# The sum of the mask bit planes moved into the TensorE array as shifted 8-bit floats, in a prologue put in another order

### What does this kernel compute?

```python
def _L1_ffn_ref(x, pos_masks, neg_masks, bits, scale):
    coeffs = jnp.exp2(bits.astype(jnp.float32))
    digits = pos_masks.astype(jnp.float32) - neg_masks.astype(jnp.float32)
    W = jnp.einsum('k,koi->oi', coeffs, digits) / scale      # masks: 8 planes of 512 x 512
    return jnp.einsum('bti,oi->bto', x, W)
...
x = x + _L0_ffn_ref(_L0_cond_ref(x, ...), ...)
x = x + _L1_ffn_ref(_L1_cond_ref(x, itok_B_0_7, W, Wr, A, B), pos_masks, neg_masks, bits, scale)
x = x + _L2_ffn_ref(_L2_cond_ref(x, ...), ...)
x = x + _L3_ffn_ref(_L3_cond_ref(x, ...), ...)
```

### What was edited?

The mask planes are laid out so that 8 planes of 16 rows lie on the 128 partitions, and TensorE reads the bytes themselves as 8-bit floats: one product with a 128x32 matrix `bitw` sums 8 planes of 32 output rows. A byte of 1 is shifted left by three bits first, in place, by four DVE operations on 128x2048 32-bit words, so that it is a normal number; the weights `bitw` carry the factor 2 to the 6th that makes up for it. The sums `w2` stand ahead of the convolution kernels' product on TensorE. The three large GpSimd operations of the prologue are gone or on DVE, the products for `M1` and `BW` stand between the steps of chunk 0, the split of the adapter rows and of most weights stands in the first pair, the last layer's weight is made in the last pair, without its trip to memory and back, and a chunk's Toeplitz tiles are loaded ahead of its x, which comes in four parts.

```diff
-        planes = mid(0, 32, u8).rearrange("p (i s k n) -> p i s k n", i=KD, s=2, k=8)
-
-        halves = [BGF[:, 0:4 * D], stage[2].rearrange("p k n -> p (k n)"),
-                  stage[3].rearrange("p k n -> p (k n)")] + [
-                      w[:, :, :, :].rearrange("p s k n -> p (s k n)").bitcast(fp32) for w in (M1, Wqk, Wc)] + [
-                          mid(0, 8), mid(8, 8)]
-        planes16 = [a.bitcast(bf16).rearrange("p (k n) -> p k n", k=8) for a in halves]
+        planes = mid(0, 32, u8).rearrange("p (s g n) -> p s g n", s=2, g=32)
...
+        w3s = [w[:, :, :].rearrange("p k n -> p (k n)").bitcast(fp32).rearrange("p (k n) -> p k n", k=2)
+               for w in (w1q, w3q)]
+        WEIGHTS = ((Wrf[:, :, :], A1W[:, :, :, 128:AW]), (a1s, A1W[:, :, :, 0:128]), (stage[1], Wc), (stage[0], Wqk),
+                   (a2s, A2), (stage[2], Wf), (bms, Bm))
...
+            for i in range(2):
+                half = slice(16 * i, 16 * i + 16)
+                sp.dma_start(planes[:, 0, half], masks_p[:, half]).then_inc(sem["masks"][i], 16)
+                sp.dma_start(planes[:, 1, half], masks_n[:, half]).then_inc(sem["masks"][i], 16)
...
-            sp.dma_start(planes[:, :, 0], masks_p).then_inc(ld["masks"], 16)
...
-            load_toeplitz(0, first=True)
-
+            load_toeplitz(0, (0, 1), first=True)
             sp.wait_ge(sem["wq_tr"], KD)
             sp.dma_start(stage[0], WqkT.rearrange(kp, p=128)).then_inc(ld["wqk"], 16)
+            load_toeplitz(0, (2, 3), first=True)
             sp.wait_ge(sem["wq_tr"], 2 * KD)
-            sp.dma_start(stage[1], W3T.rearrange(kp, p=128)).then_inc(ld["w3t"], 16)
-            sp.wait_ge(sem["sw_ps"], 1)
+            sp.dma_start(stage[1], WcT.rearrange(kp, p=128)).then_inc(ld["wc"], 16)
+            sp.wait_ge(sem["m1_ps"], KD)
             sp.dma_start(bms, BmT).then_inc(ld["bm"], 16)
...
-            sp.wait_ge(sem["w2_ps"], 2)
-            sp.dma_start(wcn, Wc1.rearrange(kp, p=128)).then_inc(ld["wcn"], 16)
...
-            sp.wait_ge(sem["w3_hi"], KD)
-            sp.wait_ge(sem["w3_lo"], KD)
-            sp.dma_start(w3d.rearrange("p (s k n) -> p s k n", s=NP, k=KD), W3s).then_inc(sem["w3_saved"], 16)
-            load_x(1)
-            load_toeplitz(1)
-            with sp.Fori(2, NCH) as c:
+            with sp.Fori(1, NCH) as c:
+                load_toeplitz(c, (0, 1))
                 load_x(c)
-                load_toeplitz(c)
+            sp.wait_ge(sem["gelu_ready"], NCH * NJ)
+            sp.dma_start(lb3[:, :], loraBT).then_inc(ld["lb3"], 16)
+            sp.dma_start(la3[:, :], loraA).then_inc(ld["la3"], 16)
+            sp.wait_ge(sem["g2_ready"], NCH * KD)
+            for i in range(2):
...
-            pl.wait_ge(ld["cst"], 16)
-            pl.wait_ge(sem["kargs"], 1)
-            G.tensor_tensor(MAG, bc(aa, [128, T, 64], 2), bc(cst[:, C_M:C_M + 64], [128, T, 64], 1),
-                            ALU.mult).then_inc(sem["mag_ready"], 1)
-
-            pl.wait_ge(sem["as_hi"], 1)
-            G.tensor_tensor(asn16[:, 1], asn, asn16[:, 0], ALU.subtract).then_inc(sem["as_lo"], 1)
-
-            pl.wait_ge(ld["masks"], 32)
-            pl.wait_ge(sem["big_args"], 1)
-            G.tensor_copy(planes16[0], planes[:, 0, 0]).then_inc(sem["numbers_p"], 1)
-
...
+            for m in range(4, 16):
                 adapters(m)
-            act.wait_ge(ld["masks"], 32)
-            numbers(1, 0), numbers(0, 1)
-            adapters(10), adapters(11), adapters(12), adapters(13)
+            act.wait_ge(sem["w2_bits"], 1)
+            for i in range(KD):
+                act.wait_ge(sem["w2_ps"], i + 1)
+                A(W2T[:, i, :], ZB[i][:, :], Cp, scale=rscl).then_inc(sem["w2_ready"], 1)
 
             for i in range(2):
                 act.wait_ge(sem["k_ready"], i + 1)
                 A(Ksb[:, 16 * i:16 * i + 16, :], YB[i][0:QN, :].rearrange("p (h r) -> p h r", h=16), Cp, scale=2.0
                   ).then_inc(sem["k_copied"], 1)
             rounded_weight(0)
-            adapters(14), adapters(15)
             integer_weight(0)
             act.wait_ge(sem["sw_ps"], 1)
             A(sw1[:, :], U[:, :], Cp).then_inc(sem["sw_row"], 1)
-
-            numbers(1, 1)
             rounded_weight(1)
-            numbers(2, 0)
-
+            integer_weight(1)
+            def split_hi(n):
+                full, split = WEIGHTS[n]
+                act.wait_ge(ARRIVED[n], 16)
+                A(split[:, 0], full, Cp, scale=SW).then_inc(sem["w_hi"], 1)
+            def m1_hi(k):
+                act.wait_ge(sem["m1_ps"], k + 1)
+                A(M1[:, 0, k, :], ZB[k][:, :], Cp, scale=SM1).then_inc(sem["m1_hi"], 1)
+            def adapter_rows_hi():
+                act.wait_ge(sem["bg_gathered"], 16 * HC)
+                act.wait_ge(sem["kd_written"], 32)
+                for g in range(HC):
+                    A(BG[:, 0, g, :], bgs[:, g], Cp, scale=SW).then_inc(sem["bg_hi"], 1)
+            def last_weight_hi(k):
+                act.wait_ge(sem["w3_sum"], k + 1)
+                A(W3[:, 0, k], w3s[k // 2][:, k % 2], Cp).then_inc(sem["w3_hi"], 1)
...
+                if first:
+                    split_hi(2), adapter_rows_hi()
+                exponent(c)
+                if first:
+                    split_hi(3), split_hi(4)
+                gated_hi(c)
                 x2_hi(c)
+                if first:
+                    split_hi(5), split_hi(6)
                 if with_next:
...
+            v.wait_ge(sem["kargs"], 1)
+            TT(MAG, bc(aa, [128, T, 64], 2), bc(cst[:, C_M:C_M + 64], [128, T, 64], 1), Mu).then_inc(sem["mag_ready"], 1)
...
+            v.wait_ge(sem["as_hi"], 1)
+            TT(asn16[:, 1], asn, asn16[:, 0], Su).then_inc(sem["as_lo"], 1)
+            link(TS(csi.bitcast(i32), itf[:, I_BITS:I_BITS + 1], 127.0 + 6.0, 8388608.0, A, Mu))
+            v.wait_ge(ld["vec"], 16)
+            step(V.reciprocal(rscl, scl))
+            step(TS(bitw, cst[:, C_W2:C_W2 + 128].rearrange("p (v n) -> p v n", v=4), csi, None, Mu))
+            own()
+            V.memset(nothing, 0.0).then_inc(sem["w2_bits"], 1)
+            for i in range(2):
+                v.wait_ge(sem["masks"][i], 32)
+                for s in range(2):
+                    part = planes[:, s, 16 * i:16 * i + 16].rearrange("p g n -> p (g n)").bitcast(i32)
+                    TS(part, part, 3, None, ALU.logical_shift_left).then_inc(sem["shifted"], 1)
             step(TS(lmask[:, :], cst[:, C_REV:C_REV + D], itf[:, I_LEN:I_LEN + 1], None, ALU.is_lt))
...
-            v.wait_ge(ld["vec"], 16)
-            step(TS(csi.bitcast(i32), itf[:, I_BITS:I_BITS + 8], 127.0, 8388608.0, A, Mu))
-            link(V.reciprocal(rscl, scl))
-            for k in range(8):
-                step(TS(powers[:, k], ident, csi[:, k:k + 1], None, Mu))
-                step(TS(minus[:, k], ident, csi[:, k:k + 1], -1.0, Mu, Mu))
+            clipped_weight(0)
             step(TS(id16[:, :], ident, SBD, None, Mu))
             step(V.tensor_copy(idb[:, :], ident))
-            own()
-            V.memset(nothing, 0.0).then_inc(sem["w2_powers"], 1)
-
-            v.wait_ge(sem["k_copied"], 2)
-            STT(Ksb[:, :, RN - 1], prm[0:QN, S_D:S_D + 32], cst[0:QN, C_DQ:C_DQ + 1],
-                Ksb[:, :, RN - 1], Mu, A).then_inc(sem["k_final"], 1)
-            clipped_weight(0)
             for i in range(KD):
                 step(TS(gx[:, i, :], ident, wsc[:, i:i + 1], None, Mu))
             own()
             V.memset(nothing, 0.0).then_inc(sem["sw_diag"], 1)
+            v.wait_ge(sem["k_copied"], 2)
+            STT(Ksb[:, :, RN - 1], prm[0:QN, S_D:S_D + 32], cst[0:QN, C_DQ:C_DQ + 1],
+                Ksb[:, :, RN - 1], Mu, A).then_inc(sem["k_final"], 1)
...
+                if first:
+                    w_lo(2), adapter_rows_lo()
+                if not with_next:
+                    scaled_lora()
...
+                if first:
+                    w_lo(3), w_lo(4)
+                if not with_next:
+                    last_weight(0), last_weight(1)
...
+            def w2(i):
+                if i == 0:
+                    pe.wait_ge(sem["w2_bits"], 1)
+                if i % 2 == 0:
+                    pe.wait_ge(sem["shifted"], i + 2)
+                pe.wait_ge(sem["ag_drained"], 13 + i)
+                for n in range(4):
+                    for g in range(4):
+                        last = mm(ZB[i][32 * g:32 * g + 32, :], bitw[:, n, :],
+                                  planes[:, n // 2, 8 * i + 2 * g + n % 2, :].bitcast(f8), n == 0, n == 3)
+                last.then_inc(sem["w2_ps"], 1)
+            def m1(k):
+                if k == 0:
+                    pe.wait_ge(sem["w2_ready"], KD)
+                    pe.wait_ge(ld["wcn"], 16)
+                    pe.wait_ge(sem["wq_drained"], KD)
+                for m in range(KD):
+                    last = mm(ZB[k][:, :], wcn[:, m, 128 * k:128 * k + 128], W2T[:, m, :], m == 0, m == KD - 1)
```

(207 more changed lines are left out.)

82 lines of the change are left out of this document (18 added, 64 removed).

### Where does the old version spend its time?

How to read it: one execution, slowest core, us unless ns; L and a number is a source line. 1 busy time by engine, 2 the same in 40 slices (tenths; PEclk the granted TensorE clock), 3 DMA queues, 4 the chain that set the end, 5 groups by cost and what they waited for, 6 DMA issues and landing times.

```text
span 500.1 us, 8244 instructions
## 1 busy us (share of the span) xinstructions
PE 434.0 (87%) x3291; PEld 236.4 (47%) x3304; DVE 346.1 (69%) x755; ACT 205.4 (41%) x287; POOL 78.8 (16%) x80
## 2 busy tenths in 40 slices
PE   0225977699879999999999999999997899999996
PEld 0225533244534646454555544565534455445553
DVE  7999587689559876778976777988576833334333
ACT  3595968716702456312266231254531243221110
POOL 3420126130212031001122001104740000000000
PEclk9999989799989999999999999999999999999999
DMA  8940657120660000042000025000120000011122
GB/s 274 407 154 5 190 204 228 53 76 10 201 216 4 3 1 0 1 169 85 3 2 1 2 72 180 0 0 0 35 90 1 1 1 1 0 43 63 71 80 84
DMA packets 19407, 37.66 MB, mean 75 GB/s; under 512 B 2576, under 2 KB 4656, under 8 KB 18992
## 3 DMA queue, kind: packets, MB, share of 16 engines
q1 hardware_dynamic: 18224, 34.87, 20.2%
q0 software_dynamic: 1152, 2.36, 1.7%
HBM read 31.90 MB, written 5.32 MB: 74 GB/s over the span
## 4 chain that ended last, share of the span: by engine, by line
PE 68%; DVE 20%; DMA 6%; issue 3%; ACT 2%; SPq 0%; DVEq 0%
PE out L1085 32%; PE out L1078 8%; PE row L1085 8%; PE row L1147 7%; DMA toeplitz<-s_kernels 5%; PE misc L1085 5%; PE row L1078 4%; PE turned L1078 2%; DVE mid L830 2%; DVE mid L829 2%; DVE mid L940 2%; DVE BG L678 1%; DVE qT L802 1%; ACT mid L478 1%; PE misc L1078 1%
## 5 line engine op out<-in xcount | busy, mean ns | idle before, releaser
L1085 PE MATMUL out<-mid,M 128*128 128x512 f16 x192 | 44.3, 379 | 2.8 <-DVE M L1042 1.5
L459 ACT ACTIVATE row_tiles<-row_tiles,cst,small 128x512 f32<-128x512 f32 x32 | 25.9, 810 | 47.8 <-DVE small L784 47.7
L1085 PE MATMUL row<-row_tiles,X 128*128 128x512 f16 x192 | 44.4, 379 | 1.1 <-DVE X L945 1.1
L1085 PE MATMUL out<-mid,Wc 128*128 128x512 f16 x192 | 43.3, 379 | 1.6 <-DVE mid L893 1.6
L1085 PE MATMUL out<-mid,Wf 128*128 128x512 f16 x192 | 43.7, 379 | 0.0
L1085 PE MATMUL out<-Wqk,mid 128*128 128x512 f16 x192 | 43.1, 379 | 0.2 <-DVE mid L913 0.2
L1147 PE MATMUL row<-toeplitz,x_in_chunk 128*64 128x512 f32 (+3 forms) x256 | 37.6, 447 | 5.8 <-DMA toeplitz<-s_kernels 5.8
L1062 DVE SCALAR_TENSOR_TENSOR toeplitz<-row,toeplitz 128x512 f16<-128x512 f32 x16 | 11.1, 692 | 37.0 <-ACT toeplitz L623 37.0
L359 POOL TENSOR_TENSOR row_tiles<-row_tiles,b_row 128x512 f32<-128x512 f32 x16 | 20.7, 1296 | 77.5 <-DVE row_tiles L819 77.4
L1147 PEld LDWEIGHTS row<-toeplitz,x_in_chunk 128*64 128x64 f32 x256 | 18.1, 140 | 26.7 <-issue 21.1
L1085 PEld LDWEIGHTS out<-mid,M 128*128 128x128 f16 x192 | 17.8, 98 | 26.7 <-DVE mid L849 5.8
(11 more groups left out here) (268 smaller groups left out, 853.6 us busy)
## 6 DMA issues: line engine op xcount, KB each, us to landing
toeplitz<-s_kernels SPq DMA_DIRECT2D x16, 512.0 KB, 4.6
x_in_chunk<-xT SPq DMA_DIRECT2D x4, 1024.0 KB, 6.3
out<-mid SPq DMA_DIRECT2D x16, 256.0 KB, 2.4
X<-w SPq DMA_DIRECT2D x2, 1024.0 KB, 15.3
mid<-masks_p SPq DMA_DIRECT2D x1, 2048.0 KB, 14.4
mid<-masks_n SPq DMA_DIRECT2D x1, 2048.0 KB, 18.8
Wf<-AsN SPq DMA_DIRECT2D x1, 1024.0 KB, 8.1
X<-WqkT SPq DMA_DIRECT2D x1, 1024.0 KB, 7.8
```

Of the source, the lines that this page charges most:

```text
L459: A(YM[:, j, :], YM[:, j, :], Id, bias=magic, scale=scale[:, j:j + 1]).then_inc(done, 1)
L1085: last = P.matmul(o, lhsT(a), rhs(b), start=start and n == 0, stop=stop and n == NP)
```

### What were the times without the change?

| | |
|---|---|
| median of 3 runs (lowest, highest) | 500.64 us (499.64, 502.82) |
| the profiled execution, its span | 501.96 us, 500.1 us |
| busy: TensorE, DVE, ScalarE, GpSimd | 434.0, 346.1, 205.4, 78.8 us |
| first 50 us, TensorE and DVE busy | 13.7 and 45.2 us |
| 50 to 100 us, TensorE and DVE busy | 38.7 and 34.8 us |
| 100 to 150 us, TensorE and DVE busy | 45.5 and 34.7 us |
| 150 to 200 us, TensorE and DVE busy | 49.9 and 40.8 us |
| 300 to 400 us, TensorE and DVE busy | 93.7 and 77.9 us |
| granted TensorE clock, mean | 0.982 |
| the low halves of M1 and BW, for which the first pair waits, end at | 126.3 us |
| DVE waits for the first gate logits of pair 0 until | 137.2 us |

### Faster or slower?

Run time went down by 3.0%.

The changed kernel takes 485.7 us in the median (484.98 to 486.44, 4 runs) against 500.14 us before. The ratio is 0.970, with a 95% interval of 0.966 to 0.975: faster, by 14.4 us.

The account below looks back on a forecast made before the run. Until about 126 us a chain alternating DVE and TensorE was taken as the bound (DVE at the start), then TensorE. Terms +7 - 17 - 8 - 4 + 5 + 2 = -15 us gave about 485 us, range 475 to 495 us.

Parts of the forecast that it names:

- The sums leave the chain: -17 us: In the first chunk: weight sums between its steps, 4.96 and 6.15 us among them, leave the chain; about 17 us saved.
- M1 between the steps: -8 us: In the first chunk: the 13.73 us of M1 products move between the steps, where DVE works; 8 us saved.
- The first convolution starts 7 us later: At the start: the kernels' last correction stands behind the first weight's rounding and clipping; start about 60 us, not 53.5 us.
- DVE's gains against its new work: At the start: dropping GpSimd's large operations gives DVE about 10 us; shifts and two operations taken over cost about 10 us.
- The wait for the Toeplitz tile goes: -4 us: Second chunk's convolution: its wait for the Toeplitz tile, loaded only at 132.89 us, goes; about 4 us saved.
- Splits moved into the first pair: +5 us: First pair: splitting adapter rows and three large weights, some 14 us of DVE work, moves in; 5 us given back.
- Last-layer work in the tail: +2 us: In the tail: last-layer work costs 2 us.
- the ten us of new work on DVE: At the start: four shifts and two operations DVE takes over, 1.2 to 2.3 us each, together about 10 us.

### Why the prediction came out at the right time, with two of its steps wrong

The forecast was 485 us and the measured time is 485.7 us. That close a match is luck: the terms of the sum were off in both directions, and the errors nearly cancelled. The first convolution started 5.5 us earlier than forecast and the stages behind the first pair came out about 5 us better, while the first chunk gained about 9 us less.

**The main cause.** Before, the products for M1 and BW, 17.3 us of TensorE time, stood bare behind the first chunk, because the plane sums that they need were spread through that chunk. The sums now come ahead of the chunk: the array reads the bytes directly, in 5.15 us, without the eight conversions that each held ScalarE or GpSimd for about 3.6 us. So M1 and BW can stand between the chunk's steps, where TensorE waits for DVE. With the M1 and BW products alone put back behind the chunk, the kernel took 496.1 us, 10.4 of the 14.4 us. The place alone is not enough either: with M1 and BW between the steps and work of the old sums' size there too, the kernel took 500.7 us.

**"The sums leave the chain: -17 us" was the step that failed.** Taking the sums out brings nothing by itself. With M1 and BW behind the chunk, about 15 us of work of the old sums' size between the steps made 495.5 us, and none 496.1 us. The two longest of the four sums, 4.96 and 6.15 us, were on the chain of waits, but two things take their place when such work goes. TensorE waits for DVE longer: it was idle for 18.6 us of the chunk's steps instead of 10.8 us. And its granted clock falls, to a mean of 0.64 instead of 0.93, so the remaining products took 33.6 us instead of about 25 us. No run took the work out and held the clock, so what the step would bring there stays open.

**"M1 between the steps: -8 us" came out at -10.4 us, but only because the sums were gone.** With work of the sums' size between the steps, moving M1 and BW there made the kernel slower, 500.7 us after 495.5 us. Sums and M1 were counted as two gains, -25 us together, but they compete for the same gaps. With M1 and BW between them the steps have 10.9 us of idle time left at a clock of 0.86, and with both loads 11.3 us at 0.88, so the second load is paid in full. Chunk 0 became 15.6 us shorter, of which about 3.6 us is the last layer's low-rank product, which moved into the last pair.

**"The first convolution starts 7 us later" was wrong: it starts 1.5 us later.** The half of this step that weighed DVE's gains against its new work held. Without the three GpSimd operations, DVE won 10.4 us (4.98 to 1.24, 3.48 to 0.18 and 3.57 to 0.23 us for three operations that ran beside them), the four shifts of the mask bytes took 1.22 us each, and the factors of the convolution kernels were ready at 39.6 us instead of 40.5 us. What I missed is that DVE had filled the time to 46.8 us before with 16 small multiplications for the old sums, which are gone. The rounding starts at 43.27 us, each clip follows its rounding by 0.7 us, and the last correction to the convolution kernels comes at 47.7 us, 0.9 us later than before and not 7 us.

The page "SBUF — State Buffer" of the Trainium skill, section "Who interferes with whom", says that DVE and GpSimd share a port pair under an exclusive lock, which some DVE operations take, `tensor_scalar` among them, so that the one that comes second waits for the other's whole instruction. The trace agrees: before, DVE's 4.98 us `tensor_scalar` began at 15.91 us and ended at 20.89 us, 1.1 us behind the end of a GpSimd operation at 19.80 us, and without GpSimd beside it takes 1.24 us.

**"The wait for the Toeplitz tile goes: -4 us" held.** The 2.88 us in pair 0 is gone, and the first half of chunk 1's convolution behind it, which took 5.90 us at a granted clock of 0.76, takes 4.53 us at 1.00: 4.3 us together. The next two pairs lost waits of 1.04 and 0.91 us as well, which the sum did not have. The convolution of chunk 1 now follows without a gap. TensorE's timeline of the changed kernel:

```profile
122.86 1.46 PE L1066 MATMUL out<-mid,M 128*128 128x512 f16 x6
124.25 4.53 PE L1160 MATMUL row<-toeplitz,x_in_chunk 128*64 128x512 f32 x32
129.23 0.66 PE L1221 MATMUL misc<-cst,mid 128*128 128x128 f32 x4 [0.45 <-DVE mid L842]
129.72 1.46 PE L1066 MATMUL out<-mid,M 128*128 128x512 f16 x6
134.16 2.76 PE L1066 MATMUL out<-mid,BW 128*128 128x512 f16 x12 [2.98 <-DVE mid L848]
```

**"Splits moved into the first pair: +5 us" held too.** The splitting of weights into halves makes DVE later there. The pair took 83.3 us after 82.4 us, 0.85 us more, although those 4.3 us went, so something else cost about 5.1 us. TensorE waits for DVE at three places where it did not before, 0.45, 2.98 and 1.64 us, 5.1 us together. The last line above shows the longest: DVE runs a 2.28 us split and a 0.68 us one from 129.1 us, and the product waits 2.98 us for DVE.

**"Last-layer work in the tail: +2 us" cost nothing that the trace shows.** From the last pair's first M1 product to the end it is 130.3 us after 131.4 us.

**What the sum did not have.** TensorE was idle for 5.05 us ahead of the first pair of convolutions, and the granted clock in it was 0.61 instead of 1.00 in the kernel before, which made it 2.9 us longer. That gave away part of what the shorter chain won. The four DVE operations that shift the mask bytes had been counted, within the ten us of new work on DVE, and with them left out the kernel took 482.2 us: they cost about 3 us of the gain.

How the remaining gain of about 4 to 5 us divides between the conversions that went, the Toeplitz order, the moved low-rank product and the moved splits was read from the traces alone; none of these was undone by itself.

### What carries over to other kernels?

A piece on the chain of waits is worth its length only if nothing takes its place when it goes. Before counting it, ask what the engine would wait for without it, and whether its clock would hold: here 18 us of TensorE work between DVE's steps cost 4 us, and removing about 15 us saved none, half of it lost to waits for DVE and half to a lower clock. Gaps are one budget, so add up all the work that is to go into them, and ask what stands bare behind the stretch, because that is what the freed gaps can take: work moved there is cheap once, and the second load cost its full 15 us. An early form of an input (here a sum ready ahead of the chunk) can pay through the order that it allows more than through the work that it saves.

### What did the runs show of the hardware?

- **Added work that kept the clock up made a stretch shorter.** With the M1 products behind the chunk, TensorE did short groups of products between waits for DVE, and the granted clock was 0.50 from 75 to 105 us, the lower of its two levels (1.2 and 2.4 GHz). One step's four products with the first weight took 1.89 us there, and 1.04 us in the kernel with added work between the steps, at a granted clock of 1.00. So the chunk's steps took 1.6 us less (52.2 to 50.6 us) with about 15 us of added products whose results nobody reads.
- **Products of 32 columns ran at nearly four times the rate.** 64 products of 128x32 with 128x512 took 5.15 us (80 ns each), and 44 more without waits 2.55 us (58 ns each), against 3.63 us for 16 of 128x128 (227 ns each), all at a granted clock of 1.00. The small ones read 8-bit floats and the large ones 16-bit. The Trainium skill, "TensorEngine Tiling (Array Packing)", section "Theoretical Speedup", gives up to four times for a dimension of at most 32; 227 over 58 is 3.9, so the trace agrees.
- **The array takes the smallest 8-bit floats.** TensorE counted an unshifted mask byte as 2 to the -9, so that a factor of 2 to the 9th in the small weights stands in for the shift. The shift buys nothing here and costs about 3 us.
